# Perceiver block: ScalarE's high parts of the next context, its S copies and VectorE's memsets change places

## The chip, the cores and the metric

The kernel runs on one core of a Trainium2 chip. Its engines are TensorE (PE), VectorE (DVE), ScalarE (ACT), GpSimd (POOL) and SyncE (SP, which here only issues DMAs). Each has its own list of instructions and works through it in the written order; semaphores join the lists. The metric is the time of one execution on the device in microseconds.

## What is computed

One perceiver block on x, 16 batches of 64 rows of 512, with a context of 512 keys for each batch:

```python
x = x + xattn(layernorm(x), ctx, ctx)    # 16 heads of 64; its own layernorm on the output
x = x + attn(layernorm(x))               # self-attention, 16 heads of 32, rope
x = x + ffn(layernorm(x))                # 8 experts of 2048, the best two for each row
```

The change touches only the first line. In it, for each batch b:

```python
k = ctx @ Wk + bk; v = ctx @ Wv + bv
scores = q @ k.T / 8; attn = softmax(scores); out = attn @ v
```

Matrix products with fp32 accuracy are made of fp32r products: each operand is split into a high part (a rounded copy) and a low part (the original less the high part), and three products replace one: high x high, high x low, low x high.

## The kernel before

**The cross attention** is one loop over n = 0 to 127, b = n // 8, j = n % 8, written out in each engine's list. In step n TensorE makes project_k(n) (12 matmuls, k of two heads for all 512 keys of batch b), scores(n-1), two or so of the products of v, in two of eight steps weigh (attn @ v for four steps), and the transposes of the probabilities of step n-2.

**The products of v** follow Strassen's scheme in Winograd's form, seven instead of eight: P1 to P7 for each half batch G = 2b, 2b+1. Their left sides are blocks of ctx and the four sums S1 to S4 of blocks of ctx (tiles CS; S1 and S4 are formed in the tiles tS0 and tS1), the right sides blocks and sums of Wv (tiles T and B). The order over steps is: P1 at n % 4 = 2; P6 (S2) and P2 at 3; P7 (S3) and P4 at 0; P5 (S1) and P3 (S4) at 1. So for the first half G = 2b of batch b, P5 and P3 stand in step j = 1 of that batch, and P1 in step j = 6 of the batch before. In the profile P3 is "psum<-B,S", P5, P6 and P7 are "psum<-T,S", P4 "psum<-T,ctx", P1 and P2 "psum<-B,ctx". VectorE adds the products into the tiles V (lines 1077 to 1092), ScalarE moves P1 (line 1527).

**ScalarE in step n** (lines 1533 to 1579): evicts kT (high part, two instructions, line 1541) once project_k(n) is there; copies the halves of the scores of step n-1 (Pr, 1549); waits for VectorE's row maximum; Exp (1551); where they are due, the move of P1 and the four pieces of Ohr (j = 2, 6) or the four copies of the block-diagonal q (qs, 1506, j = 3, 7); copies the transposed probabilities (PT, 1563). Behind that stand the copies that the change moves: `sums_high` makes the high part of S2, S3, S1, S4 (line 1495), and `ctx_high(b + 1, c)` that of one half of the next batch's ctx (line 1427, from the tiles raw). Each of these is one ACTIVATE.

**VectorE in step n** makes the low part of kT (1115), adds the two halves of the scores (1122), the negated row maximum (1124), additions for v, the reciprocal and the scaling of Pr (1129, 1131), and more additions for v.

**POOL** runs through `ctx_low(b)` (1788), `ctx_sums(b)` (1795 to 1803, the four S), `sums_low(b)` (1813, their low parts, in the order S2, S3, S1, S4), and between them stores results (1833). At b = 2 it also issues two additions into the residuals by DMA. **SP** loads the next ctx into the raw tiles once `ctx_sums` has freed them (semaphore `split_done`).

**What waits for what around the change.** P3 waits for the low part of S4 (`s_lo`), this for the high part. P5, P7 and P4 each wait for an addition on VectorE (`v_done`). project_k of the next batch and its P1 wait for the low part of ctx (`ctx_lo`). scores(n) wait for the low part of kT of step n and for the addition of the scores of step n-1, which frees their banks.

**Ahead of the loop** VectorE clears the halves of the four tiles qs (line 1045, four memsets, semaphore `qbd_zero`), forms S1 to S4 of batch 0 once its ctx is loaded a second time (1049 to 1054), and makes their low parts (1060). ScalarE makes their high parts, waits for `qbd_zero`, builds qs for the first half batch (`build_qbd(0)`), and enters the loop.

Of the kernel before, what the change touches and what calls it, by code (L numbers as in the profile page):

```python
# [7 lines left out]
F32 = mybir.dt.float32  # L8
# [11 lines left out]
def perceiver_block(nc, a, out):  # L20

    B, TB, D = 16, 64, 512
# [15 lines left out]
    with ExitStack() as stack:  # L38
        base = -(-nc.sbuf_base // 64) * 64

        def place(name, kb, shape, dt=F32):
            return nc.alloc_sbuf_tensor_at(name, shape, dt, offset=base + int(kb * KB))
# [53 lines left out]
        ctx = [[place(f"ctx{r}{i}", o + 16 * r + 8 * i, [P, KD, NKEY], F32R) for i in range(2)] for r in range(2)]  # L96
# [5 lines left out]
        qs = [[place(f"qs{h}{r}", o + 32 + 4 * r + 2 * h, [P, NJ // 2, P], F32R) for r in range(2)] for h in range(2)]  # L102
# [72 lines left out]
        def sem(name):  # L175
            return stack.enter_context(nc.semaphore(name))
# [11 lines left out]
        NS = B * NJ  # L188
# [11 lines left out]
        def ctx_load(b, c):  # L200
            return (L_CTX0 if b == 0 else L_CTX + 2 * (b - 1)) + c


        def sum_load(b, c):
            return (L_S0 if b == 0 else L_CTX + 2 * (b - 1)) + c
# [29 lines left out]
        def v_products(n):  # L235

            if n < 2:
                return ((0, "P1"), (0, "P6")) if n == 0 else ((0, "P2"), (0, "P7"), (0, "P4"))
            G, names = {2: ((n + 2) // 4, ("P1",)), 3: ((n + 1) // 4, ("P6", "P2")), 0: (n // 4, ("P7", "P4")), 1: ((n - 1) // 4, ("P5", "P3"))}[n % 4]
            return (((0, "P5"), (0, "P3")) if n == 2 else ()) + (tuple((G, name) for name in names) if G < NG else ())  # L240
# [17 lines left out]
        q_psum, q_done, v_moved, qbd_zero = sem("q_psum"), sem("q_done"), sem("v_moved"), sem("qbd_zero")  # L258

        k_psum, k_hi, k_lo, v_psum, v_done = (sem(n) for n in ("k_psum", "k_hi", "k_lo", "v_psum", "v_done"))  # L260
# [8 lines left out]
        norm_out, x_copied, residual_added = sem("norm_out"), sem("x_copied"), sem("residual_added")  # L269
# [690 lines left out]
        def vector_program(v):  # L960
# [78 lines left out]
            weight_sums(0)  # L1039
            weight_sums(1)  # L1040
            v.wait_ge(q_psum, 2 * NJ)
            for r in range(2):
                for h in range(2):
                    own, other = slice(64 * h, 64 * h + 64), slice(64 - 64 * h, 128 - 64 * h)
                    v.memset(qs[h][r][other, :, other].bitcast(F32), 0.0).then_inc(qbd_zero, 1)
            x0, x1_ = (raw[raw_of[sum_load(0, c)]][:].rearrange("p (a b) -> p a b", a=2) for c in range(2))
            for c in range(2):
                v.wait_ge(raw_loaded[raw_of[sum_load(0, c)]], 16 * (raw_turn[sum_load(0, c)] + 1))
# [9 lines left out]
            for i, (name, src) in enumerate((("S2", CS["S2"][1]), ("S3", CS["S3"][1]), ("S1", tS[0]), ("S4", tS[1]))):  # L1058
                v.wait_ge(s_hi, i + 1)
                v.tensor_tensor(CS[name][1][:], src[:], CS[name][0][:], ALU.subtract).then_inc(s_lo, 1)  # L1060
            def build_qbd(u):
                b, half = divmod(u, 2)
                for h in range(2):
                    own, other = slice(64 * h, 64 * h + 64), slice(64 - 64 * h, 128 - 64 * h)
                    q = qs[h][u % 2]
                    v.wait_ge(qbd_hi, 4 * u + 2 * h + 1)
                    v.tensor_tensor(q[own, :, other], qb[b % 2][own, HALF * half:HALF * (half + 1), :], q[own, :, own], ALU.subtract).then_inc(qbd_lo, 1)
# [37 lines left out]

            v.wait_ge(qbd_zero, 4)
            build_qbd(0)
            for n in range(NS + 1):
                b, j = divmod(n, NJ)
                if n < NS:  # L1110
                    for h in range(2):
                        own, other = slice(64 * h, 64 * h + 64), slice(64 - 64 * h, 128 - 64 * h)
# [4 lines left out]
                if n >= 1:  # L1117
                    m, r = n - 1, (n - 1) % 3
# [15 lines left out]
                if n % HALF == 3 and n // HALF + 1 < NS // HALF:  # L1134
                    build_qbd(n // HALF + 1)
# [286 lines left out]
        def scalar_program(s):  # L1422
            def split_high(n, hi):
                r = raw_of[n]
                src = raw[r][:] if len(hi.shape) == 2 else raw[r][:].rearrange("p (a b) -> p a b", a=hi.shape[1])
                s.wait_ge(raw_loaded[r], 16 * (raw_turn[n] + 1))
                s.activation(hi, src, ACT.Copy).then_inc(split_hi, 1)  # L1427
# [9 lines left out]
                s.wait_ge(xnT_psum, t + 1)  # L1437
                s.activation(xnT[0][:, :, t * P:(t + 1) * P], src, ACT.Copy).then_inc(xnT_hi, 1)

            def ctx_high(b, c):  # L1440
                split_high(ctx_load(b, c), ctx[b % 2][0][:, 2 * c:2 * c + 2, :])

            def weight_highs(kk):

# [23 lines left out]
            for half in range(2):  # L1468
                for j in range(NJ):
# [3 lines left out]
                    n = half * NJ + j  # L1473
# [14 lines left out]
            def sums_high(b, names):  # L1488
                for i, name in enumerate(("S2", "S3", "S1", "S4")):
                    if name in names:  # L1490
                        s.wait_ge(s_sum, 4 * b + (2, 4, 1, 3)[i])
                        if name in ("S1", "S4") and b:
                            s.wait_ge(v_psum, 14 * b - (name == "S1"))
                        src = tS[0] if name == "S1" else tS[1] if name == "S4" else CS[name][1]
                        s.activation(CS[name][0][:], src[:], ACT.Copy).then_inc(s_hi, 1)  # L1495
# [25 lines left out]
            def move_v(G, name):  # L1521

                if name == "P1":
                    s.wait_ge(v_psum, 7 * G + 1)
                    if v_room(G):
                        s.wait_ge(o_psum, v_room(G))
                    s.activation(v_tile(G, 1, 0), v_bank(G, name), ACT.Copy).then_inc(v_moved, 1)
# [5 lines left out]
            for n in range(NS + 3):  # L1533
                b, j = divmod(n, NJ)
                if n < NS:
                    s.wait_ge(k_psum, n + 1)
                    if n >= 2:
                        s.wait_ge(s_psum, n - 1)
                    for h in range(2):
                        own = slice(64 * h, 64 * h + 64)  # L1540
                        s.activation(kT[n % 2][h][own, :], bank[n % 2][own, :], ACT.Identity, bias=bkc[own, j:j + 1]).then_inc(k_hi, 1)  # L1541
                if 0 <= n - 1 < NS:
                    m, r = n - 1, (n - 1) % 3
                    s.wait_ge(s_psum, m + 1)
                    if m >= 2:
                        s.wait_ge(pT_psum, m - 1)
                    for h in range(2):
                        rows, other = slice(64 * h, 64 * h + 64), slice(64 - 64 * h, 128 - 64 * h)
                        s.activation(Pr[m % 2][rows, :], bank[4 + h][other, :], ACT.Copy).then_inc(s_exp, 1)  # L1549
                    s.wait_ge(s_max, 3 * m + 3)  # L1550
                    s.activation(Pr[m % 2][:], Pr[m % 2][:], ACT.Exp, bias=smn[:, r:r + 1], accum_out=ssum[:, r:r + 1]).then_inc(s_exp, 1)  # L1551
                for G, name in v_products(n):
                    move_v(G, name)
                if n % HALF == 3 and n // HALF + 1 < NS // HALF:
                    build_qbd(n // HALF + 1)
                if n >= 6 and n % HALF == 2 and n < NS + 2:
                    o_high(n // HALF - 1)
                if 0 <= n - 2 < NS:
                    m = n - 2
                    s.wait_ge(pT_psum, m + 1)  # L1560
                    if m >= HALF:
                        s.wait_ge(o_psum, m - HALF + 1)
                    s.activation(PT[m % HALF][:], bank[6], ACT.Copy).then_inc(pT_done, 1)
                if n < NS and b and j == 0:
                    sums_high(b, ("S4",))
                if n < NS and b + 1 < B and j < 2:
                    if n == 0:
                        s.wait_ge(norm_out, 16)
                    elif j == 0:
                        s.wait_ge(k_psum, n)  # L1570
                        s.wait_ge(v_psum, 14 * b)
                    ctx_high(b + 1, j)
                if n < NS and b + 1 < B and j in (4, 5):
                    sums_high(b + 1, ("S2",) if j == 4 else ("S3", "S1"))
                if n in (NS - 4, NS - 2):
                    if n == NS - 4:
                        s.wait_ge(v_psum, 7 * NG - 3)
                    for c in (n - NS + 4, n - NS + 5):
                        split_high(L_WO + c, Wo[0][:, 2 * c:2 * c + 2, :])
# [11 lines left out]
            for t in range(NT + 2):  # L1591
                if 0 <= t - 2 < NT:
                    nx_normal(t - 2)
                if t < NT:
                    w, c = divmod(t, 2)
# [384 lines left out]
        block.sync(sync_program)  # L1980
        block.tensor(tensor_program)
        block.vector(vector_program)
        block.scalar(scalar_program)
        block.gpsimd(gpsimd_program)

# [66 lines left out]
```

## Time and profile before

| | |
|---|---|
| runs of the kernel before | 1715.29, 1724.94, 1724.01 us; median 1724.01 |
| the profiled execution | 1715.29 us; its span 1713.5 us |
| mean granted clock of TensorE | 0.976 |
| busy, share of the span | PE 93%, PEld 77%, DVE 73%, ACT 59%, POOL 28% |
| the loop, 79 to 970 us (891 us) | PE 862.6, PEld 691.3, DVE 732.0, ACT 631.4, POOL 274.7 us busy; clock 1.00 |

Engines are named as in the profile: PE is the matmuls, PEld the weight loads, which overlap them. A row of a timeline gives the start, the duration, the engine and line, what is written and read, how many instructions it merges (x2), and in brackets the idle time ahead of it and what ended that. Instructions that follow one another on an engine overlap a little, so start-to-start times say more than durations. "L1541" is line 1541 of the kernel. A wait for several semaphores is put down to the one that came last.

### The profile page before, as it was taken

To read this page: it belongs to the slowest core of one execution; us is meant where nothing else is said; L and a number is where in the kernel's file an instruction comes from. 1 tells how busy PE (TensorE), PEld (TensorE's weight loads), DVE (VectorE), ACT (ScalarE), POOL (GpSimd) and SP (SyncE) were. 2 spreads that over 40 slices of the span, in tenths; PEclk is the share of its full clock that TensorE was granted. 3 is DMA by queue.
4 is the path that set the end of the run, shared out by engine and by line. 5 is a ranking of instruction groups with operands and counts; after the bars stand their busy time and mean duration, and the time that the engine had idled before them with its cause. 6 is when DMAs were issued, how large, how long until landed. Compare 5 with 4: busy or idle time off the path is not lost. (4 is left out here: it accounts for less than half of the span.)

```text
span 1713.5 us, 28267 instructions
## 1 busy us (share of the span) xinstructions
PE 1592.5 (93%) x10538; PEld 1318.4 (77%) x10538; DVE 1256.7 (73%) x2234; ACT 1008.1 (59%) x1966; POOL 483.5 (28%) x429
## 2 busy tenths in 40 slices
PE   7889999999999999999999887996799999999997
PEld 6677778777877778777877665774688888888886
DVE  3778888888888888888888675777668539548852
ACT  5557776777767776777767533443555336435641
POOL 2223323332343223332340061456411002102101
PEclk9999999999999999999999998997899999999999
DMA  6720472201220112201203660113847427527721
GB/s 230 277 81 25 74 138 69 69 7 63 69 69 22 55 62 69 69 7 63 69 14 111 198 216 33 53 48 100 273 130 241 149 87 232 164 98 216 228 64 21
DMA packets 80674, 182.58 MB, mean 107 GB/s; under 512 B 28596, under 2 KB 35124, under 8 KB 79968
## 3 DMA queue, kind: packets, MB, share of 16 engines
q1 hardware_dynamic: 61488, 140.79, 24.2%
q0 software_dynamic: 19024, 39.60, 9.9%
q8 instruction: 105, 1.72, 0.4%
q14 instruction: 57, 0.47, 0.1%
HBM read 152.48 MB, written 64.05 MB: 126 GB/s over the span
## 5 line engine op out<-in xcount | busy, mean ns | idle before, releaser
L512 PE MATMUL psum<-ctx,Wk 128*128 128x512 f32 x1536 | 384.6, 399 | 0.0
L512 PEld LDWEIGHTS psum<-ctx,Wk 128*128 128x128 f32 x1536 | 279.6, 189 | 55.1
L512 PE MATMUL psum<-xgT,Wh 128*128 128x224 f32 (+5 forms) x1536 | 246.8, 313 | 11.4 <-issue 7.5
L1115 DVE SCALAR_TENSOR_TENSOR kT<-psum,bkc,kT 64x512 fp32r<-64x512 f32 x256 | 191.9, 750 | 75.7 <-ACT kT L1541 71.5
L512 PEld LDWEIGHTS psum<-xgT,Wh 128*128 128x128 f32 x1536 | 224.9, 193 | 29.0 <-issue 9.8
L892 PE MATMUL psum<-Wh,hs 128*128 128x512 f32 x981 | 244.4, 394 | 0.3 <-DVE hs L1390 0.3
L1551 ACT ACTIVATE Pr<-Pr,smn 128x512 f32<-128x512 f32 x128 | 92.7, 724 | 234.8 <-DVE smn L1124 234.8
L892 PEld LDWEIGHTS psum<-Wh,hs 128*128 128x128 f32 x981 | 180.3, 189 | 34.1 <-DVE hs L1390 0.7
L1741 ACT ACTIVATE gl<-psum,b1c 128x512 f32<-128x512 f32 x128 | 87.7, 686 | 197.2 <-PE psum L512 197.1
L1122 DVE TENSOR_TENSOR Pr<-psum,Pr 64x512 f32<-64x512 f32 x256 | 176.3, 689 | 12.7 <-ACT Pr L1549 4.7
L1541 ACT ACTIVATE kT<-psum,bkc 64x512 fp32r<-64x512 f32 x256 | 174.2, 681 | 10.3 <-PE psum L512 6.1
L966 DVE TENSOR_TENSOR Wh<-raw,Wh 128x1024 fp32r<-128x1024 f32 x128 | 155.5, 1219 | 10.0 <-ACT Wh L1427 9.5
L512 PE MATMUL psum<-T,S 128*128 128x512 f32 x576 | 150.4, 397 | 10.1 <-DVE V L1082 4.6
L1549 ACT ACTIVATE Pr<-psum 64x512 f32<-64x512 f32 x256 | 151.6, 592 | 10.6 <-PE psum L642 4.3
L1427 ACT ACTIVATE Wh<-raw 128x1024 fp32r<-128x1024 f32 x128 | 134.4, 1054 | 31.8 <-DMA raw<-in_W 31.3
L1388 DVE CAST hs<-gl 128x512 fp32r<-128x512 f32 x128 | 54.8, 428 | 121.5 <-ACT gl L1741 121.0
L1944 POOL DMA_INDIRECT out_x<-xg,meta x22 | 37.3, 1694 | 369.5 <-DVE xg L1380 367.4
L512 PEld LDWEIGHTS psum<-T,S 128*128 128x128 f32 x576 | 106.5, 189 | 42.8 <-issue 17.2
L1813 POOL TENSOR_TENSOR S<-tS,S 128x512 fp32r<-128x512 f32 x30 | 38.4, 1278 | 276.7 <-ACT S L1495 276.7
L512 PE MATMUL psum<-B,ctx 128*128 128x512 f32 x384 | 101.7, 400 | 2.7 <-DVE V L1089 2.7
L1788 POOL TENSOR_TENSOR ctx<-raw,ctx 128x1024 fp32r<-128x1024 f32 x30 | 72.9, 2431 | 68.7 <-ACT ctx L1427 68.7
L1390 DVE TENSOR_TENSOR hs<-gl,hs 128x512 fp32r<-128x512 f32 x128 | 88.7, 693 | 4.4
(194 smaller groups left out, 2618.7 us busy)
## 6 DMA issues: line engine op xcount, KB each, us to landing
raw<-in_W SPq DMA_DIRECT2D x128, 512.0 KB, 4.3
raw<-in_ctxT SPq DMA_DIRECT2D x34, 512.0 KB, 5.2
expert_rows<-in_spare_rows SPq DMA_DIRECT2D x16, 1042.0 KB, 8.9
xg<-expert_rows POOLq DMA_DIRECT2D x32, 256.0 KB, 5.8
q_rows<-qst POOLq DMA_DIRECT2D x16, 256.0 KB, 4.8
qb<-q_rows SPq DMA_DIRECT2D x16, 256.0 KB, 6.5
high_parts<-Ohr POOLq DMA_DIRECT2D x32, 128.0 KB, 4.1
low_parts<-Olo POOLq DMA_DIRECT2D x32, 128.0 KB, 4.0
```

Source lines behind the costliest of these rows:

```text
L512: mm = pe.matmul(dst, l, r, start=n == 0, stop=n == len(pairs) - 1)
L892: mm = pe.matmul(bank[3 + c], hr[x][:, c * P:(c + 1) * P], Wh[i][y][:, 512:1024], start=i == 0 and m == 0, stop=i == NI - 1 and m == 2)
L966: v.tensor_tensor(lo, src, hi, ALU.subtract).then_inc(split_done[r], 1)
L1115: v.scalar_tensor_tensor(k[other, :], bank[n % 2][own, :], bkc[own, j:j + 1], k[own, :], ALU.add, ALU.subtract).then_inc(k_lo, 1)
L1122: v.tensor_tensor(Pr[m % 2][rows, :], bank[4 + h][rows, :], Pr[m % 2][rows, :], ALU.add).then_inc(s_max, 1)
L1390: v.tensor_tensor(lo, gl[n % HS][:], hi, ALU.subtract).then_inc(h_lo, 1)
L1427: s.activation(hi, src, ACT.Copy).then_inc(split_hi, 1)
L1541: s.activation(kT[n % 2][h][own, :], bank[n % 2][own, :], ACT.Identity, bias=bkc[own, j:j + 1]).then_inc(k_hi, 1)
L1549: s.activation(Pr[m % 2][rows, :], bank[4 + h][other, :], ACT.Copy).then_inc(s_exp, 1)
L1551: s.activation(Pr[m % 2][:], Pr[m % 2][:], ACT.Exp, bias=smn[:, r:r + 1], accum_out=ssum[:, r:r + 1]).then_inc(s_exp, 1)
L1741: s.activation(gl[n % HS][:], bank[n % 3], ACT.Gelu, bias=b1c[:, col:col + 1]).then_inc(gelu_done, 1)
L1788: g.tensor_tensor(lo, raw[r][:].rearrange("p (a b) -> p a b", a=2), hi, ALU.subtract).then_inc(ctx_lo, 1)
```

## The change

Four edits, all of order; no operation is added or left out.

- VectorE's four memsets of qs go from ahead of the sums S of batch 0 to behind their low parts.
- ScalarE makes both halves of the next ctx's high part together, at the head of step j = 0, ahead of the eviction of kT; before, one half came at the end of step j = 0 and one at the end of j = 1. The waits for `k_psum` and `v_psum` (in step 0: `norm_out`) come with them.
- S1's high part goes from j = 5 to j = 6.
- S4's high part goes from the end of step j = 0 of its own batch to j = 7 of the batch before. S2 and S3 stay at j = 4 and 5.

```diff
@@ VectorE, ahead of the loop
             v.wait_ge(q_psum, 2 * NJ)
-            for r in range(2):
-                for h in range(2):
-                    own, other = slice(64 * h, 64 * h + 64), slice(64 - 64 * h, 128 - 64 * h)
-                    v.memset(qs[h][r][other, :, other].bitcast(F32), 0.0).then_inc(qbd_zero, 1)
...
                 v.tensor_tensor(CS[name][1][:], src[:], CS[name][0][:], ALU.subtract).then_inc(s_lo, 1)
+            for r in range(2):
+                for h in range(2):
+                    own, other = slice(64 * h, 64 * h + 64), slice(64 - 64 * h, 128 - 64 * h)
+                    v.memset(qs[h][r][other, :, other].bitcast(F32), 0.0).then_inc(qbd_zero, 1)
@@ ScalarE
-            def ctx_high(b, c):
-                split_high(ctx_load(b, c), ctx[b % 2][0][:, 2 * c:2 * c + 2, :])
+            def ctx_high(b):
+                for c in range(2):
+                    split_high(ctx_load(b, c), ctx[b % 2][0][:, 2 * c:2 * c + 2, :])
...
                 if n < NS:
+                    if j == 0 and b + 1 < B:
+                        if n:
+                            s.wait_ge(k_psum, n)
+                            s.wait_ge(v_psum, 14 * b)
+                        else:
+                            s.wait_ge(norm_out, 16)
+                        ctx_high(b + 1)
                     s.wait_ge(k_psum, n + 1)
...
-                if n < NS and b and j == 0:
-                    sums_high(b, ("S4",))
-                if n < NS and b + 1 < B and j < 2:
-                    if n == 0:
-                        s.wait_ge(norm_out, 16)
-                    elif j == 0:
-                        s.wait_ge(k_psum, n)
-                        s.wait_ge(v_psum, 14 * b)
-                    ctx_high(b + 1, j)
-                if n < NS and b + 1 < B and j in (4, 5):
-                    sums_high(b + 1, ("S2",) if j == 4 else ("S3", "S1"))
+                if n < NS and b + 1 < B and j in (4, 5, 6, 7):
+                    sums_high(b + 1, (("S2", "S3", "S1", "S4")[j - 4],))
```

## Rows read from the trace of the kernel before

**Rows 1.** Waits of TensorE, 140 to 980 us: total us, times, longest
```profile
PE psum L512 <- POOL S L1813: 11.5, 15, 0.8
```

**Rows 2.** Waits of ScalarE, 140 to 915 us, the only row of the answer
```profile
ACT Pr L1551 <- DVE smn L1124: 205.4, 113, 1.8
```

**Rows 3.** Timeline, ScalarE, 186 to 216 us: start us, duration us, engine, line
```profile
192.82 1.39 ACT L1541 ACTIVATE kT<-psum,bkc 64x512 fp32r<-64x512 f32 x2
...
197.99 0.58 ACT L1563 ACTIVATE PT<-psum 128x512 f32<-128x512 f32 x1
198.47 0.62 ACT L1495 ACTIVATE S<-tS 128x512 fp32r<-128x512 f32 x1
198.99 1.04 ACT L1427 ACTIVATE ctx<-raw 128x1024 fp32r<-128x1024 f32 x1
199.94 1.38 ACT L1541 ACTIVATE kT<-psum,bkc 64x512 fp32r<-64x512 f32 x2
...
206.51 1.38 ACT L1541 ACTIVATE kT<-psum,bkc 64x512 fp32r<-64x512 f32 x2
...
213.41 1.39 ACT L1541 ACTIVATE kT<-psum,bkc 64x512 fp32r<-64x512 f32 x2
```

**Rows 4.** Timeline, TensorE, 195 to 256 us, the first steps of a batch
```profile
198.10 1.63 PE L512 MATMUL psum<-T,S 128*128 128x512 f32 x6 [0.27 <-DVE V L1082]
...
202.34 3.00 PE L512 MATMUL psum<-ctx,Wk 128*128 128x512 f32 x12
...
209.72 3.01 PE L512 MATMUL psum<-ctx,Wk 128*128 128x512 f32 x12
```

**Rows 5.** Timeline, ScalarE and TensorE, the middle of the same batch
```profile
220.21 0.57 ACT L1563 ACTIVATE PT<-psum 128x512 f32<-128x512 f32 x1
...
220.81 1.39 ACT L1541 ACTIVATE kT<-psum,bkc 64x512 fp32r<-64x512 f32 x2
...
229.34 3.02 PE L512 MATMUL psum<-ctx,Wk 128*128 128x512 f32 x12
```

**Rows 6.** Timeline, VectorE, the same batch
```profile
195.10 1.41 DVE L1122 TENSOR_TENSOR Pr<-psum,Pr 64x512 f32<-64x512 f32 x2
...
206.18 0.68 DVE L1092 TENSOR_TENSOR V<-psum,V 128x512 f32<-128x512 f32 x1
...
207.22 1.53 DVE L1115 SCALAR_TENSOR_TENSOR kT<-psum,bkc,kT 64x512 fp32r<-64x512 f32 x2 [0.37 <-ACT kT L1541]
```

**Rows 7.** Timeline, ScalarE, the last batch
```profile
909.17 1.39 ACT L1541 ACTIVATE kT<-psum,bkc 64x512 fp32r<-64x512 f32 x2
...
921.72 1.40 ACT L1541 ACTIVATE kT<-psum,bkc 64x512 fp32r<-64x512 f32 x2 [0.66 <-PE psum L512]
...
928.90 1.40 ACT L1541 ACTIVATE kT<-psum,bkc 64x512 fp32r<-64x512 f32 x2
```

**Rows 8.** Timeline, all engines, start of the loop, 50 to 92 us
```profile
68.28 1.42 DVE L1045 MEMSET qs<- 64x256 f32 x4
...
76.37 2.93 PE L512 MATMUL psum<-T,S 128*128 128x512 f32 x6 [4.32 <-DVE S L1060]
...
76.83 1.28 DVE L1060 TENSOR_TENSOR S<-tS,S 128x512 fp32r<-128x512 f32 x2
...
76.98 1.72 ACT L1506 ACTIVATE qs<-qb 64x256 fp32r<-64x256 f32 x4
...
79.09 3.27 PE L512 MATMUL psum<-ctx,Wk 128*128 128x512 f32 x12
...
82.92 1.38 ACT L1541 ACTIVATE kT<-psum,bkc 64x512 fp32r<-64x512 f32 x2
```

**Rows 9.** Loads into the raw tiles issued between 74 and 90 us
```profile
L331 SPq DMA_DIRECT2D raw<-in_ctxT x2: 352/392/432, 75.5 to 75.9; - x2
...
DMA to landing us min/median/max: 6.4/6.8/7.3
```

**Rows 10.** Windows: stretch, busy us of each engine, PEclk, DMA share, GB/s
```profile
76.00:78.00 2.00, 1.63 (x4) 1.34 (x5) 2.00 (x4) 1.95 (x6) 0.00 (x0) 0.59 0.78 306
```
## The prediction

> **What bounds the kernel now.** I read the page first: TensorE is busy 93% of the span, ScalarE 59%, and the attention loop (128 steps, about 79 to 970 us) is more than half of it, so only this loop and its start are touched. Names used below: step n is one turn of that loop, a batch is eight steps (j = n % 8), and E(n) is the time at which ScalarE starts to evict kT of step n (line 1541).
>
> Then I read who waited for whom, on TensorE and on ScalarE. TensorE's longest wait in the loop is for a POOL subtraction: 11.5 us in 15 waits, one a batch [rows 1]. It is the low part of S4: ScalarE makes its high part after the PT copy of j = 0, POOL subtracts, and the product P3 of step j = 1 needs it [rows 3, 4]. That is what the change can win directly. But ScalarE, though it is busy little more than half the time, waits for nothing except the row maximum: 113 waits of 1.8 us, "ACT Pr <- DVE smn", is the only row of that answer, so none is for TensorE [rows 2]. The 1.8 us are a fixed round trip to VectorE inside each step. So ScalarE's list, in its written order, is a closed chain that sets the pace, and TensorE's waits are where it is held to that pace.
>
> The timeline of ScalarE gives the size of each link as start-to-start time [rows 3]. E(n) to E(n+1) contains kT, Pr, the round trip, Exp and PT. A plain step is 5.65 us: from 192.82 to 199.94 is 7.12, less the S copy (0.52) and the ctx copy (0.95). Steps j = 2 and 6 also have the V move and four Ohr pieces: 206.51 to 213.41 is 6.90. Steps j = 3 and 7 have the qs build: 213.41 to 220.81 is 7.40 [rows 3, 5].
>
> **The steady part, link by link.** The change issues the same ScalarE instructions in each batch: four S copies of 0.52, two ctx copies of 0.95. Only their places change. Before, S4 and both ctx copies (0.52 + 0.95 + 0.95 = 2.42 us) stand between E(8b) and E(8b+3). After, all three stand ahead of E(8b), in the stretch from j = 3 on. S1 goes from j = 5 to j = 6 inside one stretch, which costs and gives nothing.
>
> So I compare, for the stretch E(8b) to E(8b+3), what each engine needs. Time 0 is E(8b), here E(16) = 192.82, with E(17) = 199.94, E(18) = 206.51 and E(19) = 213.41.
> - ScalarE before: 213.41 - 192.82 = 20.59 us [rows 3]. ScalarE alone after: 20.59 - 2.42 = 18.2 us.
> - TensorE before: P5 starts at 5.28, P3 after it, held by S4; project_k of j = 2 at 9.52; project_k of j = 3 at 16.90, and its matmuls take 3.0, so kT could be evicted at 19.9. ScalarE comes at 20.59; TensorE had 0.7 us to spare [rows 3, 4].
> - TensorE after: the middle of the batch shows the same sequence without S4. There project_k starts at 229.34, which is 8.53 after E(n) = 220.81 [rows 5]; both times the chain goes through ScalarE's Pr, VectorE's V evictions and P5, which this change doesn't shorten. So 8.53 replaces 9.52. From there to the end of the next project_k I take the last batch, where both evictions wait for TensorE: 921.72 - 909.17 = 12.55, which is 9.52 plus 3.03 for the matmuls, and then 928.90 - 921.72 = 7.18 where ScalarE's own list takes 6.90 [rows 7]. After: 8.53 + 7.18 + 3.03 = 18.74 us.
> - VectorE after: its low part of kT starts 0.71 after E(n) [rows 3, 6]. In j = 1 its list from there to the end of the eviction at line 1092 takes 206.18 + 0.68 - 200.65 = 6.21 us, where 200.65 is E(17) + 0.71. After, E(8b+1) is at 5.65 and E(8b+2) at 8.53 + 3.03 = 11.56, so the next low part could start at 12.27, but VectorE is free at 5.65 + 0.71 + 6.21 = 12.57: 0.3 late, and perhaps 0.1 more if j = 0 already ends late. The round trip of that step ends as much later: 11.56 + 6.90 + 0.3 (0.4) = 18.76 (18.86) us.
>
> ScalarE would be ready at 18.2 and is held to between 18.74 and 18.86: it now waits 0.54 to 0.66 us in every batch where it waited for none. I take 0.6. The 0.99 us that TensorE gets back from S4 is less than the 2.42 us that ScalarE's list loses in that stretch. In the rest of the batch ScalarE's list is 2.42 us longer and sets the pace alone. TensorE waits there and at scores(8b), which need Pr and kT of a step that now starts two ctx copies later; it is no loss, since ScalarE doesn't wait for those scores before E(8b+1) + 1.4. Sum over b = 1 to 15: 15 x 0.6 = +9.0 us.
>
> Two corrections. The last batch has no ctx copies before either, and already waits: 928.90 - 909.17 = 19.73 against 18.2 + 0.52 = 18.72, so -1.0. After a qs build, PT to kT takes 0.60 where PT to an S copy takes 0.48 [rows 3, 5]; the S4 copy now stands there. If the 0.12 goes away, 15 x 0.12 = -1.8; if it moves along, 0. I take -1.8, by the row in which PT is followed by S.
>
> POOL's part has cover: the S lows are made earlier, and ctx_low starts at the head of the batch instead of after S4; nothing reads ctx lows before j = 6. Its queue also carries the stores of Ohr and Olo and the two residual additions, all of which have nothing late behind them. SP fetches the next ctx only once ctx_sums has freed the raw tiles, and that is timed by TensorE's V products; the raw tiles have been there for tens of us when ScalarE asks.
>
> **The start.** Before, the four memsets (1.42 us) run at 68.28, while VectorE waits for a load anyway [rows 8]; moving them wins nothing. After, they run behind the last S low, which ends at 76.83 + 1.28 = 78.11, so until 79.5, and ScalarE's first qs build (1.72) waits for them: done 81.2. Then come both ctx copies, ahead of E(0). The loads were issued at 75.5 and 75.9 and landed after 6.4 and 7.3 us [rows 9]: the first at 81.9, as before, the second at 83.2. So E(0) = 83.2 + 0.95 = 84.15. The V move starts 1.41 later and E(1) another 0.48 later: 86.04 against 82.92 [rows 8], +3.1 us. Before, the path from E(1) runs without slack through Pr, the maximum, the eviction at line 1079, P4 and project_k(2) to E(2), so the shift stays. TensorE meanwhile stands still from the end of project_k(1), 79.09 + 3.27 = 82.4 [rows 8], to scores(0) at about 86.5 (E(0) + 2.3, when VectorE's low part of kT is there). Before, a wait of 4.32 us was followed by a granted clock of 0.59, near the lower of the two levels (1.2 against 2.4 GHz), and six matmuls took 2.93 us instead of 1.5 [rows 8, 10]. If that comes a second time, P2 and P7 end late: between 0 and 0.7, and I take +0.4. Start: +3.5, with ends +3.1 and +3.8. Not counting the start at all would be the lower bound if the second load lands earlier and a later stage absorbs it; I see no such slack.
>
> **Sum.** +9.0 - 1.0 - 1.8 + 3.5 = +9.7 us on the profiled execution: 1715.3 + 9.7 = 1725.0. That execution is the fastest of three (1715.3, 1724.0, 1724.9), so against the median of 1724.0 the same +9.7 gives 1733.7. Ends of the terms: 8.1 - 1.0 - 1.8 + 3.1 = +8.4, and 9.9 - 1.0 + 3.8 = +12.7.
>
> **Rivals.**
> - A, the gap was the cost. TensorE is the busiest engine, its repeated gap goes, and the rest follows: -11.5 in the loop, +3.5 at the start, -8: 1716. For it: the gap is real and recurs 15 times. Against it: ScalarE's links add up to the period with no wait in them. The Trainium skill, "Perfetto Trace Analysis", sections Identifying the Most-Contended Engine and Optimization Strategy, says to take the engine of highest occupancy and close its gaps; by that this is the result. It decides if kT evictions of step j = 2 and 3 show no wait for TensorE and the batch gets shorter than 55.1 us ((909.17 - 192.82) / 13, [rows 3, 7]).
> - B, the pace stays exactly as it was: ScalarE's list is the same length and the 0.6 us are absorbed somewhere. Then -1.8 or 0 plus 3.5: about 1727. For it: all rows in the loop have TensorE waiting for ScalarE. Against it: the last batch, where ScalarE waits 0.66 as soon as the ctx copies are gone [rows 7].
> - C, the other side by more than 1%: scores(8b) are held until VectorE has added Pr of the step before, which ends 195.10 + 1.41 - 192.82 = 3.69 us after E(8b) [rows 6]. TensorE would stand 1.7 us there; if this isn't regained, 15 x 1.7 = 25.5 + 3.5: 1753. For it: Pr and kT of that step really come 2.4 us later. Against it: P5, which follows, is held by E(8b) + 5.28 either way, before too [rows 4]. It decides if P5 starts later than 5.3 us after E(8b).
>
> **How the numbers follow.** Chances: my forecast (+5 to +15) 0.62, A 0.12, B 0.15, C 0.07, anything else 0.04. The range 1715 to 1746 takes in A and B and, above, the upper end of the terms with about 10 us for the spread of the runs shown; C stays outside. A measurement of this kernel tells about 1% (17 us) from no change. Faster by that needs more than the whole gap: 0.03. Slower by that, above 1741: C and the tail of my forecast, 0.12. Within 1%: 0.85.
>
> **What would show it.** In the profile after: the row "POOL S" disappears from TensorE's waits. ScalarE has a new wait "kT <- PE psum", near 0.3 us twice or 0.6 once in each batch at j = 2 and 3. The batch is about 55.6 us instead of 55.1. TensorE waits about 1.7 us at scores once a batch. E(1) is near 86. I am wrong if ScalarE still shows no wait for TensorE in the loop, if the batch is not longer than before, or if E(1) isn't 3 us later.

## The result, and the profile after

| | before | after |
|---|---|---|
| median of the runs | 1724.5 us (1715.3 to 1726.1, 4 runs) | 1749.1 us (1745.9 to 1753.9, 4 runs) |
| ratio, 95% interval | 1 | 1.0158 (1.0121 to 1.0196) |
| profiled execution, span | 1715.3, 1713.5 us | 1757.3, 1755.5 us |
| mean granted clock | 0.976 | 0.958 |

The change made the kernel slower: by 1.6% by the ratio, by 24.6 us (1.4%) from median to median. I had said +9.7. The ratios here are of executions in the fast state; one execution of e1_memset, 2918 us at a mean clock of 0.80, was in a slower state and is left out.

The two profiled executions lie 42.0 us apart. The one before is the fastest of the four in the table; the one after, 1757.3 us, is not among its four and is slower than all of them. Of these, 35.6 us had come about by E(127) (994.86 against 959.26; E(n) is, as in the prediction, the start of the kT eviction of step n). The other 6.4 us lie behind the loop, where the profiled execution of before was the shortest seen: from E(127) to the end of the span it took 754.2 us, and the executions of the experiments with one part of the change 757 to 762. So the loop, not the tail, is to be explained.

From the page of the changed kernel, the first part and the clock over 40 slices:

```profile
PE 1610.5 (92%) x10538; PEld 1340.1 (76%) x10538; DVE 1258.1 (72%) x2234; ACT 1011.1 (58%) x1966; POOL 483.7 (28%) x429
...
PEclk9999999999999999999999998998799999999899
```

TensorE was busy 1592.5 us before, for the same 10,538 matmuls. It is busier by 18 us and its clock lower; in the loop the clock was 1.00 before, and is 0.97 after (150 to 925 us).

The waits of TensorE, 140 to 980 us, answer to [rows 1]:

```profile
PE psum L642 <- DVE Pr L1123: 24.8, 14, 1.8
PE psum L512 <- DVE V L1083: 11.1, 15, 0.7
PE psum L512 <- DVE V L1086: 1.3, 1, 1.3
```

And those of ScalarE, 140 to 915 us, to [rows 2]:

```profile
ACT Pr L1560 <- DVE smn L1125: 207.2, 109, 4.0
ACT kT L1550 <- PE psum L512: 15.8, 10, 2.2
```

The wait for POOL's S4 is gone, as meant. In its place TensorE stands 24.8 us at scores for VectorE's addition of Pr, 1.8 us once a batch, and 11.1 us at P5, 0.7 a batch. ScalarE, which waited only for the row maximum before, now waits 15.8 us for TensorE's project_k, in ten batches.

A batch in the timeline of ScalarE, b = 4, and E of the next one; it answers to [rows 3]:

```profile
322.01 1.37 ACT L1550 ACTIVATE kT<-psum,bkc 64x512 fp32r<-64x512 f32 x2
...
327.63 1.38 ACT L1550 ACTIVATE kT<-psum,bkc 64x512 fp32r<-64x512 f32 x2
...
332.33 0.72 ACT L1560 ACTIVATE Pr<-Pr,smn 128x512 f32<-128x512 f32 x1 [2.08 <-DVE smn L1125]
...
333.57 1.39 ACT L1550 ACTIVATE kT<-psum,bkc 64x512 fp32r<-64x512 f32 x2
...
338.57 0.72 ACT L1560 ACTIVATE Pr<-Pr,smn 128x512 f32<-128x512 f32 x1 [2.38 <-DVE smn L1125]
...
341.03 1.40 ACT L1550 ACTIVATE kT<-psum,bkc 64x512 fp32r<-64x512 f32 x2
...
378.07 0.67 ACT L1550 ACTIVATE kT<-psum,bkc 64x512 fp32r<-64x512 f32 x1
```

E(8b) to E(8b+3) takes 19.02 us where it took 20.59, and the whole batch 56.06 where it took 55.10. ScalarE shows no wait for TensorE in this batch: it is held at the row maximum, 2.08 and 2.38 us in the steps j = 1 and 2, where the plain round trip is 1.82. But this is one of the short batches. The lengths of batches 1 to 13, from E(8b) to E(8b+8), in us:

| b | before | after | | b | before | after |
|---|---|---|---|---|---|---|
| 1 | 55.11 | 57.30 | | 8 | 55.11 | 57.31 |
| 2 | 55.11 | 59.77 | | 9 | 55.11 | 56.07 |
| 3 | 55.09 | 58.58 | | 10 | 55.10 | 57.28 |
| 4 | 55.10 | 56.06 | | 11 | 55.10 | 57.32 |
| 5 | 55.10 | 57.32 | | 12 | 55.10 | 56.06 |
| 6 | 55.10 | 56.06 | | 13 | 55.10 | 57.29 |
| 7 | 55.11 | 57.28 | | | | |

Two losses are to be told apart: 0.96 us in every batch (13 x 0.96 = 12.5 us), and 1.2 us or more on top in nine of the 13 (14.9 us in sum; 1.2 to 1.3 in seven of them, 2.5 in batch 3, 3.7 in batch 2). Batch 14, not in the table, is a long one too: its E(8b) to E(8b+3) takes 20.26 us. What makes the long ones long, in the timeline of batch 1: TensorE's scores, P5 and P3, and ScalarE's eviction for j = 2:

```profile
150.18 0.70 PE L642 MATMUL psum<-kT,qs 128*128 128x512 f32 x2 [1.78 <-DVE Pr L1123]
...
151.62 2.65 PE L512 MATMUL psum<-T,S 128*128 128x512 f32 x6 [0.74 <-DVE V L1083]
...
154.07 2.14 PE L512 MATMUL psum<-B,S 128*128 128x512 f32 x6
...
159.43 1.40 ACT L1550 ACTIVATE kT<-psum,bkc 64x512 fp32r<-64x512 f32 x2 [1.45 <-PE psum L512]
```

The granted clock of that stretch, by windows (stretch, busy us of PE, PEld, DVE, ACT, POOL, then PEclk, DMA share, GB/s):

```profile
148.00:150.00 2.00, 0.40 (x2) 0.00 (x0) 1.94 (x3) 0.94 (x2) 2.00 (x2) 1.00 0.00 0
...
152.00:154.00 2.00, 2.00 (x6) 1.59 (x5) 1.94 (x4) 1.93 (x4) 1.44 (x2) 0.50 0.47 113
154.00:156.00 2.00, 2.00 (x7) 1.51 (x6) 1.90 (x4) 0.59 (x1) 0.00 (x0) 0.67 0.00 0
156.00:158.00 2.00, 2.00 (x12) 1.70 (x11) 1.97 (x4) 1.30 (x3) 0.00 (x0) 1.00 0.02 4
```

TensorE stands 1.78 us at scores and 0.74 at P5. Then the clock is 0.50, its lower level (1.2 of 2.4 GHz). P5 takes 2.65 us and P3 2.14, where six matmuls take 1.5. project_k of j = 2 is late, and ScalarE waits 1.45 us for it. In batch 3 both products are slow, 2.90 and 2.77 us, and ScalarE waits 2.17 us.

In batch 4 the same waits stand there and the clock is 1.00 all through:

```profile
325.83 0.70 PE L642 MATMUL psum<-kT,qs 128*128 128x512 f32 x2 [1.78 <-DVE Pr L1123]
327.27 1.62 PE L512 MATMUL psum<-T,S 128*128 128x512 f32 x6 [0.74 <-DVE V L1083]
```

```profile
328.00:330.00 2.00, 2.00 (x10) 1.48 (x9) 1.94 (x3) 1.93 (x4) 1.11 (x1) 1.00 0.28 68
```

The start of the loop answers to [rows 8]:

```profile
76.39 2.59 PE L512 MATMUL psum<-T,S 128*128 128x512 f32 x6 [3.87 <-DVE S L1056]
...
78.25 1.41 DVE L1060 MEMSET qs<- 64x256 f32 x4
...
79.69 1.74 ACT L1508 ACTIVATE qs<-qb 64x256 fp32r<-64x256 f32 x4 [2.60 <-DVE qs L1060]
...
83.09 2.18 ACT L1428 ACTIVATE ctx<-raw 128x1024 fp32r<-128x1024 f32 x2 [1.66 <-DMA raw<-in_ctxT]
...
85.18 1.38 ACT L1550 ACTIVATE kT<-psum,bkc 64x512 fp32r<-64x512 f32 x2
...
87.20 1.39 ACT L1550 ACTIVATE kT<-psum,bkc 64x512 fp32r<-64x512 f32 x2
...
87.67 1.19 PE L642 MATMUL psum<-kT,qs 128*128 128x512 f32 x2 [5.28 <-DVE kT L1116]
```

### The profile page after: what moved, and what is told of

Its sections match the earlier page's. It is cut to its first block and busy times, and to the rows that moved or that the text cites. A ratio compares the mean times of both kernels' runs of the same rounds, so it can differ in the third digit from the quotient of the medians.

```text
span 1755.5 us, 28267 instructions
## 1 busy us (share of the span) xinstructions
PE 1610.5 (92%) x10538; PEld 1340.1 (76%) x10538; DVE 1258.1 (72%) x2234; ACT 1011.1 (58%) x1966; POOL 483.7 (28%) x429
## 5 line engine op out<-in xcount | busy, mean ns | idle before, releaser
L512 PE MATMUL psum<-T,S 128*128 128x512 f32 x576 | 158.2, 413 | 15.0 <-DVE V L1083 11.1
L512 PEld LDWEIGHTS psum<-T,S 128*128 128x128 f32 x576 | 111.9, 197 | 45.2 <-issue 17.8
L642 PE MATMUL psum<-kT,qs 128*128 128x512 f32 x256 | 80.8, 397 | 30.7 <-DVE Pr L1123 25.5
```

The costliest lines, as they stand in the source:

```text
L512: mm = pe.matmul(dst, l, r, start=n == 0, stop=n == len(pairs) - 1)
L642: mm = pe.matmul(bank[4 + h], qs[h][u % 2][:, j, :], kT[n % 2][h][:], start=True, stop=True)
```

## The experiments

Each starts from the kernel before or from the changed one. Batches are read from E in its profile.

**Only the memsets moved** (e1_memset).

```diff
             v.wait_ge(q_psum, 2 * NJ)
-            for r in range(2):
-                for h in range(2):
-                    own, other = slice(64 * h, 64 * h + 64), slice(64 - 64 * h, 128 - 64 * h)
-                    v.memset(qs[h][r][other, :, other].bitcast(F32), 0.0).then_inc(qbd_zero, 1)
...
                 v.tensor_tensor(CS[name][1][:], src[:], CS[name][0][:], ALU.subtract).then_inc(s_lo, 1)
+            for r in range(2):
+                for h in range(2):
+                    own, other = slice(64 * h, 64 * h + 64), slice(64 - 64 * h, 128 - 64 * h)
+                    v.memset(qs[h][r][other, :, other].bitcast(F32), 0.0).then_inc(qbd_zero, 1)
```

> The kernel before with only VectorE's four memsets moved behind the low parts of S. Start theory (the cost of the start is a chain memsets, qs build, ctx copies, E(0), E(1)): the memsets end at 79.5, the qs build at 81.3, E(0) goes from 78.7 to about 81.3; the one ctx copy then follows without a wait for its load, and E(1) comes at about 84.2 instead of 82.9: +1.3 us in the loop and in all. TensorE stands about 1 us there, so its clock keeps its level. Rival: the memsets alone make the start late, E(1) at 87 and about +5 us or more.

Measured: ratio 0.9997 (0.9978 to 1.0015). E(0) is at 80.75 and E(1) at 83.75, near the 81.3 and 84.2 expected. E(4) is at 111.43 against 110.57: 0.9 us, too little to be seen in the time. The batches take 55.12 us. The memsets alone are not the cause.

**Only S1 and S4 moved** (e3_sums).

```diff
-                if n < NS and b and j == 0:
-                    sums_high(b, ("S4",))
-                if n < NS and b + 1 < B and j in (4, 5):
-                    sums_high(b + 1, ("S2",) if j == 4 else ("S3", "S1"))
+                if n < NS and b + 1 < B and j in (4, 5, 6, 7):
+                    sums_high(b + 1, (("S2", "S3", "S1", "S4")[j - 4],))
```

> The kernel before with only S1 and S4 moved (j = 6 and j = 7 of the batch before); ctx copies, memsets as before. Pace theory (ScalarE's list with its round trip to VectorE sets 55.1 us a batch, TensorE's wait for S4 is slack): the row of TensorE waiting for POOL S vanishes (11.5 us before), the batch stays at 55.1 us, the time changes by less than 2 us. Rival (TensorE's gap was the cost): batch 54.3 us, -11 us.

Measured: ratio 0.9991 (0.9976 to 1.0006), batches of 55.19 to 55.22 us, 0.1 longer than before. Its waits of TensorE, 140 to 980 us:

```profile
PE psum L512 <- DVE V L1082: 12.9, 26, 0.7
PE psum L512 <- DVE V L1089: 5.2, 14, 0.4
```

The 11.5 us for POOL are gone, and the waits for VectorE's V additions have grown from 4.6 and (in this stretch) nothing to 12.9 and 5.2: the wait has moved, not gone. TensorE's longest wait in the loop was slack. So the part of the change that removed the visible gap is worth nothing, where the rival expected 11 us; the interval reaches from -4 to +1 us.

**Only the two ctx copies moved**, for b = 1 to 14 (e2_ctx_head).

```diff
                 if n < NS:
+                    if j == 0 and 1 <= b < B - 1:
+                        s.wait_ge(k_psum, n)
+                        s.wait_ge(v_psum, 14 * b)
+                        for c in range(2):
+                            ctx_high(b + 1, c)
                     s.wait_ge(k_psum, n + 1)
...
-                if n < NS and b + 1 < B and j < 2:
+                if b == 0 and j < 2:
                     if n == 0:
                         s.wait_ge(norm_out, 16)
-                    elif j == 0:
-                        s.wait_ge(k_psum, n)
-                        s.wait_ge(v_psum, 14 * b)
                     ctx_high(b + 1, j)
```

> The kernel before with only the two ctx copies moved to the head of the batch, for b = 1 to 14; S copies, memsets and batch 0 as before. Theory of the copies (they are what makes the loop slower: TensorE stands at scores(8b), its clock falls in many batches, and ScalarE then waits for it at j = 2): E(8b) to E(8b+3) is 1 us longer than its share of 55.1 because P3 still waits for S4 (12.55 + 7.18 = 19.7 against 18.7), plus about 1.2 us where the clock falls; 14 x (1.0 to 2.3): +14 to +32 us. Rival (the S copies' new places or the start are what costs): +0 to +3 us.

Measured: ratio 1.0107 (1.0075 to 1.0138), +20.9 us of medians. Eight of the batches 1 to 13 take 56.2 us, 1.07 more than before, as worked out (P3 still waits for S4; E(8b) to E(8b+3) is 6.15 + 6.40 + 7.18 = 19.7 us); four take 56.7, and batch 2 59.2. Over batches 1 to 13 that is 19.0 us, against 27.4 with the whole change. So the place of the ctx copies alone makes about two thirds of the loss by these batches and by the ratios, and 85% by the medians.

**The changed loop with the start of before** (e4_loop_only): all of the change in the loop for b = 1 and up; memsets and batch 0's ctx copies as before. Against the changed kernel, beside the memsets:

```diff
-                    if j == 0 and b + 1 < B:
+                    if j == 0 and 1 <= b < B - 1:
...
+                if b == 0 and j < 2:
+                    if n == 0:
+                        s.wait_ge(norm_out, 16)
+                    ctx_high(b + 1, j)
```

> The changed kernel with the start of the kernel before: memsets early, batch 0's two ctx copies at the ends of steps 0 and 1; the rest as changed. If start and loop add up: E(2) at 92.5 and E(3) at 103.2 as before (the changed kernel has 97.1 and 109.3), so 6 us less than the changed kernel, and the batches 56.1 to 57.3 us as there: about +20 us against before. Rival: the start's delay is absorbed or recurs, and this is as slow as the changed kernel.

Measured: ratio 1.0124 (1.0102 to 1.0147). The batches are those of the changed kernel, 56.06 and 57.2 to 57.3 us, and batch 2 57.94. The start came out otherwise than expected: E(3) is at 108.41, not 103.2, though nothing of the start was changed. In this execution the step from E(2) to E(3) took 13.5 us, in the kernel before 10.7. The clock differs there as well: between 100 and 106 us it is 0.50 in e4_loop_only and 1.00 in the kernel before. The start varies from one execution to another: in the four kernels that have batch 0's ctx copies and memsets in the old order, E(3) is at 103.2 (before), 103.5 (e3_sums), 106.5 (e2_ctx_head) and 108.4. In the first two the clock is 1.00 from 88 to 104 us, in the other two it falls to 0.50 on the way. The 1.0124 lies below the 1.0158 of the whole change, but the intervals overlap, so the share of the start isn't settled; the loop holds most of the loss.

**The wait at scores filled with work** (e5_fill): the changed kernel with

```diff
+            FILL = 5
...
                 pe.wait_ge(k_lo, 2 * n + 2)
+                if n and n % NJ == 0:
+                    for i in range(FILL):
+                        pe.matmul(bank[n % 2], Wk[0][:, 0, 0:P], ctx[n // NJ % 2][0][:, 0, :], start=True, stop=True)
                 if n:
                     pe.wait_ge(s_max, 3 * n - 1)
```

> The changed kernel with five more matmuls (128x512, 0.23 us each, 75 in all, about 17 us of TensorE's time) in each batch, issued while TensorE stands at scores(8b) for VectorE; they write a bank that project_k of the next step overwrites, so the output is the same. Clock theory (in about two of three batches the standing of 1.8 + 0.7 us makes the granted clock fall to the lower level, the next products take nearly twice as long, and that costs 1.3 us more than in the other batches): with the wait filled the clock stays up, every batch takes the 56.06 us that the undisturbed ones took, and the time falls by some 12 to 16 us against the changed kernel in spite of the added work. Rival (the longer batches come from something else, such as loads or POOL): no gain, or 5 us and more slower for the added matmuls.

**The changed kernel again** (e8_changed_again), on the same chip.

> The changed kernel itself, on this chip, beside the others. If the lower clock falls by chance in each execution, the batches that take 57.3 instead of 56.06 us will be other ones than in the first profile; if a fixed cause makes them, the same ones. Either way about 1.015 of the time before.

Measured: the changed kernel 1755.0 us, ratio 1.016 (1.0121 to 1.0200); with the five added matmuls 1742.9 us, ratio 1.0107 (1.0071 to 1.0144). More work on TensorE made it 12.1 us faster; the slowest of the four filled executions (1746.1) is faster than the fastest of the four changed ones (1749.4). The clock over nearly fourteen batches, in the first profile of the changed kernel (the repeated one has 0.98) and in the filled one (windows as above):

```profile
150.00:925.00 775.00, 740.20 (x4816) 600.26 (x4817) 621.64 (x1114) 540.70 (x1083) 247.67 (x194) 0.97 0.20 56
```

```profile
150.00:925.00 775.00, 757.96 (x5003) 607.81 (x5003) 633.17 (x1135) 549.52 (x1106) 250.33 (x195) 1.00 0.21 57
```

The filled kernel's longest wait of TensorE, 140 to 980 us; the wait at scores is down to 0.3 us ahead of the added matmuls:

```profile
PE psum L512 <- DVE V L1088: 11.2, 14, 0.8
```

With the filling, batches 1 and 3 to 13 take 56.05 to 56.10 us, and ScalarE has no wait for TensorE left. Over batches 1 to 13 that is 730.9 against 742.3 us in the changed kernel on the same chip. So it is shown that the lower clock makes the long batches and that the wait at scores is needed for it: with that wait filled and the one at P5 left as it was, the clock stays up. The wait alone is not enough, since the short batches have it too. In the repeated changed kernel the long batches are the same ones as in the first profile except batch 1, which is short (56.06). In all three profiles of this loop (with e4_loop_only) batches 6, 9 and 12 are short and 5, 7, 8, 10, 11 and 13 long; neither "by chance" nor "fixed" describes that alone, and what selects them stays open.

**VectorE's list shortened** (e9_short_vector): as e5_fill, with

```diff
-                    v.tensor_scalar(Pr[m % 2][:], Pr[m % 2][:], srec[:, r:r + 1], None, ALU.mult).then_inc(p_done, 1)
+                    wide_ = 64 if n % NJ < 2 and n < NS else NKEY
+                    v.tensor_scalar(Pr[m % 2][:, 0:wide_], Pr[m % 2][:, 0:wide_], srec[:, r:r + 1], None, ALU.mult).then_inc(p_done, 1)
```

> The kernel with the filled wait (clock up, 56.08 us a batch), in which VectorE scales only 64 of the 512 columns of the probabilities in steps j = 0 and 1 (line 1132 of the changed kernel; the rest of those probabilities stays unscaled, so the output differs). That takes about 0.35 us off VectorE's list in each of the two steps. Theory of the late VectorE (E(8b) to E(8b+3) takes 19.0 us, because VectorE's list of j = 0 and 1 is longer than ScalarE's plain step and the next row maximum comes late): the stretch falls to TensorE's own limit, 8.53 + 3.03 + 7.18 = 18.74, the batch to 55.8 us. Rival (TensorE alone or ScalarE's own list makes the 19.0): the batch stays at 56.08.

This kernel leaves out part of the scaling, so its output is wrong; it was executed once. In that execution the batches take 55.72 to 55.76 us (batch 2 57.35), 0.34 less than with the full scaling; E(8b) to E(8b+3) is 5.62 + 5.89 + 7.18 = 18.69 us, with 18.74 expected. So the 19.02 us were VectorE's. In the changed kernel one sees it as a missing bracket: VectorE at the turns from step j = 0 to 1 and from 1 to 2 of batch 4.

```profile
327.89 0.68 DVE L1086 TENSOR_TENSOR V<-psum,V 128x512 f32<-128x512 f32 x1
328.60 1.53 DVE L1116 SCALAR_TENSOR_TENSOR kT<-psum,bkc,kT 64x512 fp32r<-64x512 f32 x2
...
334.12 0.68 DVE L1093 TENSOR_TENSOR V<-psum,V 128x512 f32<-128x512 f32 x1
334.84 1.53 DVE L1116 SCALAR_TENSOR_TENSOR kT<-psum,bkc,kT 64x512 fp32r<-64x512 f32 x2
```

The low part of kT follows the last addition at once, 0.97 and 1.27 us after E(33) = 327.63 and E(34) = 333.57, where 0.71 is what it takes when VectorE is free, and where it idled 0.37 us in [rows 6].

**The copies in ScalarE's own wait** (e6_in_gap), from the kernel before: all six copies of a batch go between the Pr copies and Exp, where ScalarE waits for the row maximum.

```diff
                         s.activation(Pr[m % 2][rows, :], bank[4 + h][other, :], ACT.Copy).then_inc(s_exp, 1)
+                    if n < NS and b + 1 < B and j in (1, 2):
+                        if n == 1:
+                            s.wait_ge(norm_out, 16)
+                        elif j == 1:
+                            s.wait_ge(k_psum, n)
+                            s.wait_ge(v_psum, 14 * b)
+                        ctx_high(b + 1, j - 1)
+                    if n < NS and b + 1 < B and j in (4, 5, 6, 7):
+                        sums_high(b + 1, (("S2", "S3", "S1", "S4")[j - 4],))
                     s.wait_ge(s_max, 3 * m + 3)
...
-                if n < NS and b and j == 0:
-                    sums_high(b, ("S4",))
-                if n < NS and b + 1 < B and j < 2:
...
-                    ctx_high(b + 1, j)
-                if n < NS and b + 1 < B and j in (4, 5):
-                    sums_high(b + 1, ("S2",) if j == 4 else ("S3", "S1"))
```

> The kernel before with all six copies of a batch (S1 to S4, both ctx halves) placed between the Pr copies and Exp, where ScalarE waits 1.8 us for VectorE's row maximum: ctx at j = 1 and 2, S2, S3, S1, S4 at j = 4 to 7; memsets and all else as before. Pace theory: ScalarE's list loses 4 x 0.52 + 2 x 0.95 = 4.0 us a batch, so it would take 51.1; TensorE alone needs six steps of 6.39 and two of 7.18, 52.7 us, and becomes the bound: 15 x 2.4 = 36 us less, about 0.98 of the time before. Rival (TensorE's waits set the time): only the wait for S4 is saved, at most 11 us. Rival (VectorE is slowed or the copies push Exp late): no change.

Measured: 1687.3 us, ratio 0.9773 (0.9739 to 0.9807), and batches of 52.85 to 52.96 us where 52.7 was expected. Its waits of ScalarE and of TensorE, 140 to 925 us, and the windows of the loop:

```profile
ACT Pr L1560 <- DVE smn L1124: 173.8, 119, 2.7
```

```profile
PE psum L663 <- issue: 2.5, 1, 2.5
PE psum L642 <- DVE Pr L1122: 0.7, 1, 0.7
```

```profile
296.36:875.40 579.04, 579.04 (x3906) 474.42 (x3905) 500.13 (x897) 443.79 (x874) 199.73 (x155) 1.00 0.17 54
```

ScalarE's wait for the maximum has shrunk from 205.4 to 173.8 us in about as many steps. TensorE is busy in 579.04 of 579.04 us and no longer waits inside a batch. The same instructions, in another order, take 37.4 us less than before and 67.8 less than with the change.

**The qs copies in the wait too** (e7_gap_qs).

```diff
                         sums_high(b + 1, (("S2", "S3", "S1", "S4")[j - 4],))
+                    if n % HALF == 3 and n // HALF + 1 < NS // HALF:
+                        build_qbd(n // HALF + 1)
                     s.wait_ge(s_max, 3 * m + 3)
...
-                if n % HALF == 3 and n // HALF + 1 < NS // HALF:
-                    build_qbd(n // HALF + 1)
```

> The kernel of the six copies in the wait for the row maximum, with the four qs copies of j = 3 and 7 (1.63 us) in it too. If TensorE is the bound once the copies are in there, this changes nothing more than 3 us (52.7 us a batch stay). If ScalarE's list still set the pace, another 2 x 1.6 us a batch would go: 48 us.

Measured: 1684.1 us, ratio 0.9769 (0.9732 to 0.9805): not told apart from the one before. The batches take 52.62 to 52.86 us. ScalarE's waits, 140 to 925 us:

```profile
ACT Pr L1562 <- DVE smn L1124: 147.6, 90, 2.9
ACT kT L1541 <- PE psum L512: 15.7, 40, 0.6
```

Now ScalarE waits for TensorE, at kT in 40 steps: the pace has passed to TensorE, and more room on ScalarE buys about 0.2 us a batch (52.64 against 52.87 us in most), too little to be told in the time.

## Why the prediction was wrong

Point by point, by its own steps.

- **ScalarE's list sets the pace, TensorE's wait for S4 is slack: right.** Moving the S copies alone gave nothing (e3_sums). Taking 4.0 us off ScalarE's list gave 2.2 us a batch, down to TensorE's own limit (e6_in_gap).
- **The stretch E(8b) to E(8b+3), 18.74 to 18.86 us: 19.02.** The place was right, VectorE's share was too small. I put 0.3 to 0.4 us of lateness on j = 2 alone; it is late in j = 1 too, passes this on, and the step from E(8b+2) to E(8b+3) is 7.46 us instead of 7.2 to 7.3. The term "15 x 0.6" should have been 15 x 0.86. I also had ScalarE wait for TensorE at kT in every batch, 0.54 to 0.66 us. In the undisturbed batch there is no such wait; ScalarE is held by VectorE's row maximum instead. E(8b+2) came 11.56 us after E(8b), the very number that I had from TensorE's project_k: TensorE and VectorE are ready there within 0.1 us of each other, so that this number came out is partly luck.
- **-1.8 us because PT to an S copy takes 0.48: wrong.** The rest of the batch, E(8b+3) to E(8b+8), went from 34.5 to 37.04 us, 2.5 more, and not 2.42 - 0.12. In e3_sums, where one S copy of 0.52 us moved into this stretch, it grew by 0.63. With both, the undisturbed batch lost 0.96 us and not 0.48.
- **"TensorE waits there and at scores(8b) ...; it is no loss": this is the step that failed.** I had the wait nearly to the tenth (about 1.7; it is 1.78 here), and had priced a fall of the clock after a wait at the start of the loop, but not here, where the wait recurs fourteen times. Such a wait costs nothing by itself: e5_fill fills it with matmuls, and the batches are the undisturbed ones. The lower clock behind it stretches P5 and P3 onto the path. In the profiled execution this made the greater part of 14.9 us in batches 1 to 13; e5_fill took back 11.4 us in the same stretch on its chip. There the whole change costs 30.4 us from median to median (1724.6 to 1755.0); the clock makes 12.1 of them, and the 18.3 us that are left are still nearly twice my +9.7, by the two batch terms above and batch 2. The Trainium skill ("TensorE: Matmul & The Clock Gate", Part 1) says that the array's clock is gated to half when TensorE is idle and comes back with sustained activity; the 0.50 after the waits and the 1.00 from 156 us on agree. In batch 4, behind the same waits, the clock stayed at 1.00.
- **The start, +3.5: too small in the profiled execution.** The chain memsets, qs build, load, ctx copies, E(0), E(1) held link by link; the load landed at 83.1 where I had the two at 81.9 and 83.2, so E(1) came at 87.20 instead of 86.04. The clock fell after the wait of 5.28 us, as priced, and again before E(3) (12.26 us from E(2), before 10.66), which wasn't. E(4) is 6.1 us later than before. As the start varies by up to 5 us with its order unchanged, and with it the clock (e4_loop_only), this part of the difference can't be read from one pair of profiles.
- **Batch 2.** Its 59.8 us hold something else as well: also with the clock kept up it took 57.94 (e5_fill). In the changed kernel VectorE's scaling of Pr took 2.37 us there instead of 0.49, while POOL, behind the two residual additions, was at the ctx lows and the stores of Ohr and Olo:

```profile
203.17 1.61 POOL L1838 DMA_DIRECT2D residuals<-in_bo  x1
...
204.13 2.20 POOL L1838 DMA_DIRECT2D residuals<-in_beta  x1
...
205.05 5.99 POOL L1788 TENSOR_TENSOR ctx<-raw,ctx 128x1024 fp32r<-128x1024 f32 x2
...
209.13 2.37 DVE L1132 TENSOR_SCALAR Pr<-Pr,srec 128x512 f32<-128x512 f32 x1
...
209.69 2.09 POOL L1833 DMA_DIRECT2D high_parts<-Ohr  x1
```

  I had written that nothing late stands behind those DMAs. Before, they were issued at the same point of POOL's list but later in the batch (7.6 us after E(16), after the change 0.5 us ahead of it), and VectorE's scaling took 0.49 us. The slow scaling is there in e4_loop_only, e5_fill and e8_changed_again too (2.38 us each). The Trainium skill ("SBUF — State Buffer", Who interferes with whom) says that VectorE's tensor_scalar and a GpSimd instruction can exclude one another through a shared pair of ports for the whole instruction; the row fits that, and no run here tested it. It costs about 1.9 us once.
- **The rivals.** A (the gap was the cost, -8) is refuted by e3_sums: closing the gap of the busiest engine was worth nothing, because that engine wasn't what set the pace. By the rule of the Trainium skill named there ("Perfetto Trace Analysis", Optimization Strategy) the gaps of this engine were the first to close; the measurement decides against it here. B (pace unchanged) fell with the 0.96 us. C had its place right (scores held until VectorE has added Pr, 1.7 us) and its time near (1753), but its mechanism wrong: the standing isn't added to the batch, 15 x 1.7; the clock behind it is, by 1.2 us in seven batches of 13 and by more in two. P5 starts 5.26 us after E(8b), as I had said it would.

In numbers: instead of 9.0 - 1.0 - 1.8 + 3.5, the profiled execution shows by E(4) +6.1, in batches 1 to 13 +27.4 (12.5 of the new order, 14.9 of the clock and of batch 2), and about +2 in the rest of the loop. The range ended at 1746 and the median came 3 us above it; it had no term for the clock in the loop.

## What to carry to other kernels

When two engines' lists are nearly of one length, ask whose list has no wait that another engine could end sooner: that one sets the pace, and the gaps of the busiest engine may be nothing but its pace showing through. Bunching copies can cost time even where their sum stays the same; in a fixed round trip to another engine they can be free, and here six copies moved into it gave 2.3%. And a wait of TensorE that is covered should still be priced: with the clock at its lower level behind it, what comes next takes up to twice as long (here 2.65 us instead of 1.5).

## What the runs showed that I had not expected

- Behind two waits of 1.78 and 0.74 us, one after the other, the clock fell in about two batches of three, whereas in the kernel before, with waits of 0.3 and 0.8 us each batch, and in e5_fill, with 0.3 at scores and 0.8 at P5, it kept 1.00 in the loop. In e2_ctx_head, with waits of 1.17 and 0.74 us and mostly a third of 0.77 us for S4, it cost 0.5 us in four batches of 13.
- 75 matmuls whose result nothing reads made the changed kernel 12.1 us faster (1755.0 to 1742.9 us).
- With equal instructions, the order of six ScalarE copies out of a batch moves the whole kernel between 1687 and 1755 us.
